# A gated cross-attention block with a quantised FFN: the FFN's second up product one slot later, its down product one slot earlier, the value projection one slot later, and the last but one entry's second up product left in place

## The chip, the cores and the metric

The kernel runs on one core of one Trainium2 chip. The metric is the device time of one execution in microseconds (us), from several runs; lower is better.

The engines are named as in the profile: PE is TensorE (matrix products), PEld its weight loads, DVE is VectorE, ACT is ScalarE, POOL is GpSimd, SP is SyncE (it only issues transfers here). Each engine executes its own instructions strictly in the order in which they are written, and waits at semaphores for the others.

## What is computed

There are B = 8 batch entries of 128 channels by 256 positions. The reference, cut to what matters:

```python
# cross attention: 16 heads of 8 channels, masked softmax over 256 source positions
q = Wq @ layernorm(x) + bq;  k = Wk @ ctx + bk;  v = Wv @ ctx + bv
dot = q_h.T @ k_h / sqrt(8);  dot = mask * dot - (1 - mask) * 1e6
x = x + tanh(g_xattn) * (softmax(dot) * mask) @ v
# FFN, 256 -> 1024 -> 256, activations rounded to 8 bits, weights to three values
h = silu(act_quant(layernorm(x)) @ weight_quant(W1).T)
x = x + tanh(g_ffn) * act_quant(h) @ weight_quant(W2).T
```

`act_quant` needs the largest absolute value of each row before it can round, so the second product of the FFN can't begin before all 1,024 columns of h are known.

## The kernel before

**Slots.** The work is a software pipeline over 64 slots, numbered s; one slot is one pair of heads of one entry, so an entry b has the 8 slots 8b to 8b+7. In a slot PE computes the scores of pair s for the exponentials (into `ps_exp`, line L1044), mixed with the scores of the pair seven slots ahead for their row maxima (into `ps_max`, L1037), and then the product of earlier probabilities with the values (`ps_pv`, L1060). ACT takes the exponential (L584), DVE takes the two row maxima (`row_max`, L752, two instructions a slot). From slot 57 on there are no row maxima left. I write S41 for the moment at which the first score product of slot 41 begins.

**Everything else hangs on the slots.** Tables give for each other step the slot in which it is written on its engine, behind the slot's own work. For entry b, `ENTRY_EVENTS` gives the distance from slot 8b: att (10) gathers the attention output on PE and divides by the sums on DVE; back (11) turns it back and adds it to x (DVE L785), and POOL normalises it to y; y_max and y_quant (14) find the largest value and round (POOL L421); y_turn (16) transposes y on PE (L1097); upa (17) and upb (19) are the two halves of the product with W1 (PE L1106), ha and hb their activation (ACT tanh L637, then DVE L800, here called silu), ra and rb their row maxima (DVE L805), h_quant (20) the scale and the rounding of h on POOL (five instructions on single columns, then L440, `hq`), h_turn (23) the transposes of h (PE L1119, ACT copy L642), down (25) the product with W2 (PE L1129, eight matmuls) and the addition to x on DVE (L850). The last entry has its own table, `LAST_EVENTS`. So three entries are under way at once: in slots 40 to 47, entry 5 is in its attention, entry 4 in att to y_max, entry 3 in its FFN.

**Inputs of the next pair of entries.** Every 16 slots k (slots 17 and 33), q (19 and 35) and v (13, 29 and 45) of two later entries are projected on PE; ACT adds the bias of k and q (L555), DVE that of v (L708), POOL masks them. `V_AT = 3` puts v at slot 16p - 3. A transpose of the negated maxima ("shift") stands in slots 1 and 5 of each eight; in slot 1 it is followed by an ACT copy (L622) and a transfer issued by ACT (L625).

**Rings of banks.** Two rings of PSUM banks tie the engines together. `ps_max` has three banks, given out in the order of `vec_order`: two for each slot's maxima, one each for v, att, back and down. `ps_exp` has two, in the order of `exp_order`: one for each slot's exponentials, one each for shift, k, q, y_turn, upa, upb and h_turn. PE may write a bank only when the user two (or three) places before it in the order has been read out. So a slot followed by one such step in `ps_exp` can't be followed by the next slot before this slot's exponential is done.

```python
elif n >= VEC: pe.wait_ge(S["vec_out"], n - VEC + 1)      # take_vec, in short
what, i = exp_order[n - 2]                                # take_exp: whose bank it was
if what == "exp": pe.wait_ge(S["exp_done"], i + 1)
elif what in ("upa", "upb"): pe.wait_ge(S["up_out"], 2 * i + 1 + (what == "upb"))
```

The events of a slot are written with the later entry first, so in slot 41 PE has shift, upa (entry 3) and down (entry 2) in this order.

Of the kernel before, what the change touches and what calls it, by code (L numbers as in the profile page):

```python
# [18 lines left out]
def gated_block(nc, x, ctx_in, mask, g_xattn, g_ffn, Wq, bq, Wk, bk, Wv, bv, W1, W2, out):  # L19
    B, C, T = x.shape  # L20
# [20 lines left out]
    with ExitStack() as ctx:  # L41
        def sb(name, shape, dt):
            return ctx.enter_context(nc.sbuf_tensor(name, shape, dt))
# [4 lines left out]
        def sem(name):  # L48
# [70 lines left out]
        hb = sb("hb", [128, FF], F32)  # L119
# [22 lines left out]

        FIRST_EVENTS = {"first2": -7, "second": -5, "first3": -3, "rows_k": -4, "rows_q": -4, "turn_v": -2, "copy_v": -2,
                        "mrow": -2, "v": -1, "clear_qk": -2, "clear_v": 2}
        V_AT = 3

        HALF_EVENTS = {"shift": 4 - AHEAD}
        ENTRY_EVENTS = {"att": 10, "back": 11, "y_max": 14, "y_quant": 14, "y_turn": 16, "upa": 17, "ha": 17, "ra": 18,
                        "upb": 19, "hb": 19, "rb": 20, "h_quant": 20, "h_turn": 23, "down": 25}

        LAST_EVENTS = {"att": 10, "back": 11, "y_max": 12, "y_turn": 12, "upa": 15, "ha": 15, "ra": 15, "upb": 15, "hb": 15,
                       "rb": 15, "h_quant": 15, "h_turn": 18, "down": 19}
# [5 lines left out]
        def events(s):  # L158

            use = [(w, n) for n in range(2 * B) for w, at in HALF_EVENTS.items() if s == HP // 2 * n + at]  # L160
            use += [(w, 0) for w, at in FIRST_EVENTS.items() if s == at]
            use += [(w, p) for p in range(1, PAIRS) for w, at in PAIR_EVENTS.items() if s == 16 * p - AHEAD + at]
            use += [("v", p) for p in range(1, PAIRS) if s == 16 * p - V_AT]
            use += [("load_w", i) for i in W_LOADS.get(s, ())]
            use += [(w[:-1], int(w[-1])) if w[-1] in "0123" else (w, 0) for w, at in W_EVENTS.items() if s == at]

            return use + [(w, b) for b in reversed(range(B)) for w, at in (LAST_EVENTS if b == B - 1 else ENTRY_EVENTS).items()
                          if s == HP * b + at]

        def beside(g):  # L170
# [6 lines left out]
        for s in range(-AHEAD, LAST):  # L177
            g = s + AHEAD
            if 0 <= s < SLOTS:
                exp_order.append(("exp", s))  # L180
            if g < SLOTS and not beside(g):
                vec_order += [("max", 2 * g), ("max", 2 * g + 1)]
            if beside(g + 1):
                exp_order.append(("max", g + 1))
            vec_order += [u for u in events(s) if u[0] in ("v", "w_total", "att", "back", "down")]
            exp_order += [u for u in events(s) if u[0] in MIX or u[0] in ("upa", "upb", "w_turn")]
# [28 lines left out]
        def _(sp):  # L215
# [66 lines left out]
            for s in range(-AHEAD, SLOTS):  # L282
                for what, n in events(s):
                    if what == "fixed":
                        fixed(n)
                    if what == "rows_k":
                        qk_to_rows("k", n)
                    if what == "rows_q":
                        qk_to_rows("q", n)
                    if what == "load_w":  # L290
                        load_weights(n)
# [932 lines left out]
```

## Time and profile before

| | |
|---|---|
| time, median of 3 runs | 215.13 us (215.07 to 215.82) |
| the profiled execution | 217.99 us, its span 216.1 us |
| mean granted TensorE clock | 0.953 |
| PE busy | 187.0 us, 87% of the span |
| DVE busy | 139.9 us, 65% |
| ACT busy | 114.0 us, 53% |
| POOL busy | 92.5 us, 43% |

The profiled execution is longer than the median run. The span runs from the first to the last instruction. In a row of the timeline the first number is the start from the start of the span, the second how long the instruction (or the group) lasted; "x8" says that eight of them are merged; what stands in brackets is the idle time of the engine before it and what ended it. Some 70 us at the start (loads, the first entries, the weights) and some 30 us at the end (the FFN of the last entries alone) have another pattern than the middle.

### The profile page before, as it was taken

What the parts mean: (1) busy time and instruction counts of PE and PEld (TensorE: products, weight loads), DVE (VectorE), ACT (ScalarE), POOL (GpSimd) and SP (SyncE); (2) the same over time, 40 slices, a digit from 0 to 9 for tenths busy, and PEclk for the clock granted to TensorE, in tenths of its full rate; (3) what the DMA queues carried; (4) which work ended last, traced back from release to release, by engine and by line L of the source; (5) the groups of instructions that cost most, each with busy time, mean ns of one, the idle gap of its engine ahead of it and who ended that gap; (6) DMA issues with size and microseconds to landing.
All of it is one profiled execution on the core that took longest, in us unless ns stands there. A gap on an engine that the chain in (4) does not pass through costs nothing.

```text
span 216.1 us, 5135 instructions
## 1 busy us (share of the span) xinstructions
PE 187.0 (87%) x1998; PEld 110.2 (51%) x1998; DVE 139.9 (65%) x276; ACT 114.0 (53%) x163; POOL 92.5 (43%) x159
## 2 busy tenths in 40 slices
PE   6886589868999799889898998898989889999764
PEld 6654334434665354545554645455555445647653
DVE  3589624565778469748975896498659772705672
ACT  2334134778158755664656456645565575573231
POOL 6496917200484626700676267006700740281250
PEclk9999557999699999999999999999999999999988
DMA  4891212780000011100000113000000000000001
GB/s 129 173 342 45 63 66 46 140 210 6 0 4 10 12 36 41 26 0 5 0 13 15 46 30 77 3 27 0 5 2 27 0 5 2 27 0 24 3 2 50
DMA packets 8408, 9.24 MB, mean 43 GB/s; under 512 B 1516, under 2 KB 6828, under 8 KB 8380
## 3 DMA queue, kind: packets, MB, share of 16 engines
q1 hardware_dynamic: 7576, 8.52, 15.3%
q10 hardware_dynamic: 808, 0.40, 0.9%
q8 instruction: 16, 0.26, 0.5%
q14 instruction: 8, 0.07, 0.1%
HBM read 5.66 MB, written 1.05 MB: 31 GB/s over the span
## 4 chain that ended last, share of the span: by engine, by line
PE 54%; DVE 16%; ACT 12%; POOL 6%; issue 5%; DMA 4%; SPq 1%; ACTq 1%; POOLq 0%; DVEq 0%
PE ps_exp L1044 27%; ACT probs L584 8%; DVE nmx L752 7%; PE ps_pv L1060 7%; PE ps_max L1129 3%; PE ps_max L1071 3%; PE ps_exp L1106 2%; PE ps_exp L916 2%; DMA q<-negm 2%; PE ps_max L1037 2%; DMA x_sb<-in_x 2%; PE ps_exp L1119 2%; DVE hb L800 2%; PE ps_exp L914 1%; DVE hs L805 1%
## 5 line engine op out<-in xcount | busy, mean ns | idle before, releaser
L752 DVE TENSOR_REDUCE nmx<-ps_max 128x2 f32<-128x512 f32 x122 | 79.6, 708 | 35.6 <-PE ps_max L1037 35.6
L584 ACT ACTIVATE probs<-ps_exp 128x1024 f32<-128x1024 f32 x64 | 65.4, 1022 | 59.9 <-PE ps_exp L1044 59.2
L1044 PE MATMUL ps_exp<-q,k 32*128 32x256 f32 x512 | 76.4, 416 | 14.7 <-DVE nmx L752 7.7
L1037 PE MATMUL ps_max<-k,q 32*128 32x256 f32 x488 | 73.0, 418 | 2.0 <-POOL q L342 1.3
L1044 PEld LDWEIGHTS ps_exp<-q,k 32*128 32x128 f32 x512 | 48.1, 193 | 37.6 <-issue 21.5
L1037 PEld LDWEIGHTS ps_max<-k,q 32*128 32x128 f32 x488 | 43.7, 193 | 3.0 <-POOL q L342 1.8
L1060 PE MATMUL ps_pv<-probs,v_aug 128*32 128x256 f32 x512 | 41.8, 399 | 0.0
L323 POOL TENSOR_SCALAR rstd<-mv 128x1 f32<-128x1 f32 (+1 forms) x13 | 2.9, 224 | 60.5 <-DVE mv L788 56.3
L800 DVE SCALAR_TENSOR_TENSOR hb<-hb,ps_exp 128x512 f32<-128x512 f32 x14 | 9.5, 680 | 19.7 <-ACT hb L637 19.5
L1060 PEld LDWEIGHTS ps_pv<-probs,v_aug 128*32 128x32 f32 x512 | 10.2, 109 | 21.5 <-issue 21.2
L402 POOL TENSOR_TENSOR qk<-qk,mask_b 128x512 f32<-128x512 f32 (+1 forms) x8 | 9.0, 1135 | 20.9 <-ACT qk L555 20.8
L637 ACT ACTIVATE hb<-ps_exp,ys 128x512 f32<-128x512 f32 x14 | 9.6, 686 | 7.4 <-PE ps_exp L1106 7.3
L446 POOL TENSOR_SCALAR w_q<-w_nat,wscale 128x1024 f16<-128x1024 f32 x4 | 4.5, 1117 | 15.5 <-DVE wscale L763 15.3
L1106 PE MATMUL ps_exp<-w1T,yT 128*128 128x512 bf16 x32 | 9.4, 380 | 1.5 <-ACT probs L584 0.9
L1129 PE MATMUL ps_max<-w2T,hT 128*128 128x256 bf16 x64 | 9.3, 294 | 1.6 <-ACT hT L642 1.6
L642 ACT ACTIVATE hT<-ps_exp 128x1024 bf16<-128x1024 f16 (+1 forms) x8 | 7.8, 970 | 4.8 <-PE ps_exp L1119 4.1
L805 DVE TENSOR_REDUCE hs<-hb 128x1 f32<-128x512 f32 x14 | 9.5, 676 | 0.0
L408 POOL TENSOR_SCALAR y<-x_sb,mv,rstd 128x256 f32<-128x256 f32 x7 | 8.8, 1256 | 0.8
L1071 PEld LDWEIGHTS ps_max<-sel,pv_sb 128*128 128x128 f32 x64 | 7.8, 191 | 2.5 <-DVE x_sb L850 2.1
L1071 PE MATMUL ps_max<-sel,pv_sb 128*128 128x72 f32 x64 | 8.8, 280 | 0.0
L1129 PEld LDWEIGHTS ps_max<-w2T,hT 128*128 128x128 bf16 x64 | 6.5, 104 | 4.3 <-issue 1.4
L324 POOL TENSOR_TENSOR rstd<-rstd,minus_half 128x1 f32<-128x1 f32 (+1 forms) x13 | 7.9, 605 | 1.1
(159 smaller groups left out, 240.3 us busy)
## 6 DMA issues: line engine op xcount, KB each, us to landing
w_nat<-in_L_ffn_W SPq DMA_DIRECT2D x8, 256.0 KB, 4.1
out<-x_sb SPq DMA_DIRECT2D x8, 128.0 KB, 1.9
c_sb<-in_ctx SPq DMA_DIRECT2D x3, 256.0 KB, 8.1
mask_b<-in_mask_Bx1x_fk SPq DMA_DIRECT2D x1, 768.0 KB, 6.3
k<-qk SPq DMA_DIRECT2D x12, 64.0 KB
q<-qk SPq DMA_DIRECT2D x12, 64.0 KB
x_sb<-in_x SPq DMA_DIRECT2D x1, 512.0 KB, 7.2
c_sb<-in_ctx ACTq DMA_DIRECT2D x2, 128.0 KB, 3.5
```

The source lines that it names most:

```text
L402: nc.gpsimd.tensor_tensor(qk[:, o, at], qk[:, o, at], mask_b[:, b0:2 * p + 2, :].rearrange("p b t -> p (b t)"), ALU.mult).then_inc(S["qk_r ...
L584: nc.scalar.activation(probs[:, s % PROBS, :], ps_exp[:, exp_at[("exp", s)] % 2, :], ACT.Exp).then_inc(S["exp_done"], 1)
L637: nc.scalar.activation((hb if i < B - 1 else hb_last)[:, at], bank[:, 0:512], ACT.Tanh, scale=ys[:, i, 3:4]).then_inc(S["tanh_done"], 1)
L752: nc.vector.tensor_reduce(max_columns(g, hh), ps_max[:, at % VEC, :].rearrange("t (c s) -> t c s", c=DC), AX_X, ALU.max, negate=True).then ...
L800: nc.vector.scalar_tensor_tensor(out=to[:, here], in0=to[:, here], scalar=1.0, in1=ps_exp[:, at % 2, 0:512], op0=ALU.add, op1=ALU.mult).th ...
L805: nc.vector.tensor_reduce(hs[:, b, 5 * half:5 * half + 1], (hb if b < B - 1 else hb_last)[:, 512 * half:512 * half + 512], AX_X, ALU.max, ...
L1037: return nc.tensor.matmul(bank[:, c * T:(c + 1) * T], at_rows(q4, b, h)[:, c * 128:(c + 1) * 128], at_rows(k4, b, h), start=True, stop=True)
L1044: return nc.tensor.matmul(bank[:, o:o + T], at_rows(k4, b, h)[:, c * 128:(c + 1) * 128], at_rows(q4, b, h), start=True, stop=True)
L1060: ins = nc.tensor.matmul(ps_pv[32 * j:32 * j + 32, 0:T], v_aug[:, b // 2 % 2, v0:v0 + 32], probs[:, g % PROBS, o:o + T], start=(half == 0 ...
L1071: ins = nc.tensor.matmul(bank[:, i * O_COLS:(i + 1) * O_COLS], pv_sb[:, f, c * 128:(c + 1) * 128], sel[:], start=True, stop=True)
L1106: ins = nc.tensor.matmul(bank[:, 0:512], yT[:, k * 128:(k + 1) * 128], w1T[:, k, 512 * half:512 * half + 512], start=(k == 0), stop=(k == ...
L1129: ins = nc.tensor.matmul(bank[:, 0:T], hT[:, c * 128:(c + 1) * 128], w2T[:, c, :], start=(c == 0), stop=(c == FC - 1))
```

## The change

Nothing is added or taken away; five numbers of the tables move, and one table is split in two.

```diff
-        V_AT = 3
+        V_AT = 2
...
         ENTRY_EVENTS = {"att": 10, "back": 11, "y_max": 14, "y_quant": 14, "y_turn": 16, "upa": 17, "ha": 17, "ra": 18,
-                        "upb": 19, "hb": 19, "rb": 20, "h_quant": 20, "h_turn": 23, "down": 25}
+                        "upb": 20, "hb": 20, "rb": 21, "h_quant": 21, "h_turn": 23, "down": 24}
+
+        NEXT_EVENTS = ENTRY_EVENTS | {"upb": 19, "hb": 19, "rb": 20, "h_quant": 20}
...
-            return use + [(w, b) for b in reversed(range(B)) for w, at in (LAST_EVENTS if b == B - 1 else ENTRY_EVENTS).items()
+            return use + [(w, b) for b in reversed(range(B)) for w, at in (LAST_EVENTS if b == B - 1 else NEXT_EVENTS if b == B - 2 else ENTRY_EVENTS).items()
```

For entries 0 to 5 the second half of the up product, its activation, its maximum and the rounding of h come one slot later on their engines; h_turn stays. The down product and its addition come one slot earlier for entries 0 to 6. v is projected in slots 14, 30 and 46. Entry 6 keeps upb, hb, rb and h_quant where they were, and entry 7 everything.

PE in slot 40, from the transpose of y (entry 3), through slot 41's scores to its other steps; before:

```order
L1097 MATMUL ps_exp<-ident,yq 128x128 x2
L1044 MATMUL ps_exp<-q,k 128x256 x2
L1037 MATMUL ps_max<-k,q 128x256 x2
L1044 MATMUL ps_exp<-q,k 128x256 x2
L1037 MATMUL ps_max<-k,q 128x256 x2
L1060 MATMUL ps_pv<-probs,v_aug 32x256 x4
L1090 MATMUL ps_exp<-ident,nmx 8x128 x2
L1106 MATMUL ps_exp<-w1T,yT 128x512 x2
L1129 MATMUL ps_max<-w2T,hT 128x256 x8
```

and with the change (all lines are two further down in the file):

```order
L1099 MATMUL ps_exp<-ident,yq 128x128 x2
L1131 MATMUL ps_max<-w2T,hT 128x256 x8
L1046 MATMUL ps_exp<-q,k 128x256 x2
L1039 MATMUL ps_max<-k,q 128x256 x2
L1046 MATMUL ps_exp<-q,k 128x256 x2
L1039 MATMUL ps_max<-k,q 128x256 x2
L1062 MATMUL ps_pv<-probs,v_aug 32x256 x4
L1092 MATMUL ps_exp<-ident,nmx 8x128 x2
L1108 MATMUL ps_exp<-w1T,yT 128x512 x2
```

The down product of entry 2 stands ahead of slot 41's scores, no longer behind its upa.

PE from the turn back of entry 4 in slot 43 to the end of slot 44's own work; before:

```order
L1079 MATMUL ps_max<-ident,attT 128x128 x2
L1106 MATMUL ps_exp<-w1T,yT 128x512 x2
L1044 MATMUL ps_exp<-q,k 128x256 x2
L1037 MATMUL ps_max<-k,q 128x256 x2
L1044 MATMUL ps_exp<-q,k 128x256 x2
L1037 MATMUL ps_max<-k,q 128x256 x2
L1060 MATMUL ps_pv<-probs,v_aug 32x256 x4
```

and with the change:

```order
L1081 MATMUL ps_max<-ident,attT 128x128 x2
L1046 MATMUL ps_exp<-q,k 128x256 x2
L1039 MATMUL ps_max<-k,q 128x256 x2
L1046 MATMUL ps_exp<-q,k 128x256 x2
L1039 MATMUL ps_max<-k,q 128x256 x2
L1062 MATMUL ps_pv<-probs,v_aug 32x256 x4
L1108 MATMUL ps_exp<-w1T,yT 128x512 x2
```

The second up product of entry 3 stands behind slot 44's scores and values, no longer ahead of them.

DVE near the end, from the maximum of entry 6's y to the attention output of entry 7; before:

```order
L792 TENSOR_REDUCE ys<-y 128x1
L800 SCALAR_TENSOR_TENSOR hb<-hb,ps_exp 128x512
L850 SCALAR_TENSOR_TENSOR x_sb<-ps_max,hs,x_sb 128x256
L774 RECIPROCAL rec<-ps_max 128x32
L776 TENSOR_TENSOR rec<-rec,mask_t 128x32
```

and with the change:

```order
L794 TENSOR_REDUCE ys<-y 128x1
L852 SCALAR_TENSOR_TENSOR x_sb<-ps_max,hs,x_sb 128x256
L802 SCALAR_TENSOR_TENSOR hb<-hb,ps_exp 128x512
L776 RECIPROCAL rec<-ps_max 128x32
L778 TENSOR_TENSOR rec<-rec,mask_t 128x32
```

The addition of entry 5's down product (x_sb) stands ahead of entry 6's first activation (hb), which is now the last instruction before the reciprocal that begins entry 7's attention output.

## Rows read from the trace of the kernel before

**Rows 1.** The page: the chain that ended last, by engine.
```profile
PE 54%; DVE 16%; ACT 12%; POOL 6%; issue 5%; DMA 4%; SPq 1%; ACTq 1%; POOLq 0%; DVEq 0%
```

**Rows 2.** Waits of PE, 78 to 190 us: total us, times, longest.
```profile
PE ps_exp L1044 <- DVE nmx L752: 4.9, 13, 0.5
```

**Rows 3.** Timeline of PE, slots 40 to 43: start, duration, operation, [idle before].
```profile
134.28 0.48 PE L1044 MATMUL ps_exp<-q,k 32*128 32x256 f32 x2
...
135.93 0.28 PE L1097 MATMUL ps_exp<-ident,yq 128*128 128x128 f16 x2
136.53 0.48 PE L1044 MATMUL ps_exp<-q,k 32*128 32x256 f32 x2 [0.31 <-ACT probs L584]
...
139.23 1.04 PE L1129 MATMUL ps_max<-w2T,hT 128*128 128x256 bf16 x8
140.19 0.48 PE L1044 MATMUL ps_exp<-q,k 32*128 32x256 f32 x2
...
143.09 0.48 PE L1044 MATMUL ps_exp<-q,k 32*128 32x256 f32 x2
```

**Rows 4.** Timeline of DVE between slots 41 and 42.
```profile
141.27 0.48 DVE L850 SCALAR_TENSOR_TENSOR x_sb<-ps_max,hs,x_sb 128x256 f32<-128x256 f32 x1
141.66 1.28 DVE L752 TENSOR_REDUCE nmx<-ps_max 128x2 f32<-128x512 f32 x2
```

**Rows 5.** Timeline of ACT in slot 41.
```profile
138.89 0.36 ACT L622 ACTIVATE negm<-ps_exp 8x256 f32<-8x256 f32 x1
...
139.94 0.69 ACT L637 ACTIVATE hb<-ps_exp,ys 128x512 f32<-128x512 f32 x1 [0.70 <-PE ps_exp L1106]
```

**Rows 6.** Timeline of ACT in slot 33, where k is projected.
```profile
118.15 0.69 ACT L555 ACTIVATE qk<-ps_exp,biases 128x512 f32<-128x512 f32 x1 [0.70 <-PE ps_exp L916]
```

**Rows 7.** Timeline of PE: the starts of slots 34 to 37.
```profile
119.34 0.48 PE L1044 MATMUL ps_exp<-q,k 32*128 32x256 f32 x2
...
122.03 0.48 PE L1044 MATMUL ps_exp<-q,k 32*128 32x256 f32 x2
...
125.63 0.48 PE L1044 MATMUL ps_exp<-q,k 32*128 32x256 f32 x2 [0.17 <-issue]
...
127.68 0.48 PE L1044 MATMUL ps_exp<-q,k 32*128 32x256 f32 x2 [0.34 <-DVE nmx L752]
```

**Rows 8.** Timeline of DVE in slot 35.
```profile
123.69 1.28 DVE L752 TENSOR_REDUCE nmx<-ps_max 128x2 f32<-128x512 f32 x2
```

**Rows 9.** Timeline of PE: the starts of slots 28 to 32.
```profile
103.10 0.48 PE L1044 MATMUL ps_exp<-q,k 32*128 32x256 f32 x2 [0.36 <-DVE nmx L752]
...
105.28 0.48 PE L1044 MATMUL ps_exp<-q,k 32*128 32x256 f32 x2 [0.46 <-DVE nmx L752]
...
108.13 0.48 PE L1044 MATMUL ps_exp<-q,k 32*128 32x256 f32 x2
...
110.19 0.48 PE L1044 MATMUL ps_exp<-q,k 32*128 32x256 f32 x2 [0.35 <-DVE nmx L752]
...
112.48 0.48 PE L1044 MATMUL ps_exp<-q,k 32*128 32x256 f32 x2
```

**Rows 10.** Timeline of DVE in slot 29.
```profile
105.64 0.67 DVE L805 TENSOR_REDUCE hs<-hb 128x1 f32<-128x512 f32 x1
```

**Rows 11.** Timeline of POOL in slots 30 to 32.
```profile
108.22 1.11 POOL L440 TENSOR_SCALAR hq<-hb,hs 128x1024 f16<-128x1024 f32 x1
...
111.06 0.23 POOL L412 TENSOR_SCALAR ys<-ys 128x1 f32<-128x1 f32 x1 [0.32 <-DVE ys L792]
...
112.04 0.48 POOL L421 TENSOR_SCALAR yq<-y,ys 128x256 f16<-128x256 f32 x1
```

**Rows 12.** Timeline of DVE near the end, entries 6 and 7.
```profile
197.03 0.69 DVE L800 SCALAR_TENSOR_TENSOR hb<-hb,ps_exp 128x512 f32<-128x512 f32 x1 [6.66 <-ACT hb L637]
...
198.03 0.36 DVE L774 RECIPROCAL rec<-ps_max 128x32 f32<-128x32 f32 x1
```

**Rows 13.** Windows: PE, PEld, DVE, ACT, POOL busy, clock, DMA, GB/s.
```profile
55.00:59.00 4.00, 4.00 (x33) 2.06 (x36) 2.94 (x6) 1.02 (x1) 2.23 (x2) 0.58 0.00 0
```

## The prediction

> **What bounds the kernel now.** I read the chain that ended last first: PE carries 54% of it, DVE 16%, ACT 12% [rows 1]. PE is the frame, but not alone: in the middle it still waits, thirteen times for DVE's row maxima, 4.9 us in all, 0.5 us at the longest [rows 2]. So I went through PE's timeline slot by slot, and asked at each start of a slot what held it. A slot's own work ends about 1.65 us after its start (the transpose of y begins 1.65 us behind S40) [rows 3]. Three things stretch a slot beyond that:
>
> - *No step in it:* the next slot waits for DVE's first row maximum, 2.06 us after the start (slot 30) [rows 9].
> - *One step in a `ps_exp` bank:* the next slot waits for this slot's exponential, 2.25 us (slot 40) [rows 3]. PE has some 0.3 us to spare there.
> - *Much PE work:* slot 41 with shift, upa and down takes 3.66 us, of which down is 0.96 us, from 139.23 to 140.19 [rows 3].
>
> The step from slot 42 to 43 (2.90 us) is DVE's: its row maxima of slot 42 begin at 141.66 and end at 142.94, and S43 is 143.09 [rows 3, 4]. I take 0.15 us for such a handing over.
>
> **The change part by part.**
>
> *Down into slots 24, 32, 40, 48 and 56.* The slot then holds 1.65 + 0.20 (transpose of y; its 0.28 in the row include the overlap with what follows) + 0.96 = 2.81 us of PE work against the 2.25 it lasts: the 0.3 us of cover are gone, and 0.56 us are left over, five times: **+2.80 us**.
>
> *Slots 25, 41 and 49 without down.* PE is free at 2.70 us behind the start (139.23), and the exponentials' bank of the next slot, which the shift used, is read out at 138.89 + 0.36, 2.72 us behind it [rows 3, 5]. So slot 42 could start 0.86 us earlier. But DVE holds slot 43: ACT's tanh of upa starts only at 139.94, behind ACT's copy and its transfer issue [rows 5], which nothing in the change moves; DVE then does silu, the addition of the down product (begun at 141.27) and the maxima of slot 42 (141.66) [rows 4]. Only the addition goes, 0.39 us. S43 comes 0.39 us earlier, three times. In slot 33, which also projects k, slot 34 must wait for ACT's bias, 118.15 + 0.69 and a handing over of 0.1: 118.94 instead of 119.34, 0.40 us [rows 6, 7]. Slot 17 has no down before. Sum: **-1.57 us**.
>
> *Slots 19 and 35, q without upb.* S36 is 125.63, as slot 36 needs the bank of q; with upb gone from between, it needs one that has long been read. What is left is the third bank of `ps_max`: the maxima of slot 35 end at 123.69 + 1.28 = 124.97, so S36 is 125.12, 0.51 us earlier [rows 7, 8]. Slot 36 takes the upb, and with it the 2.25 us of a slot with one bank, against 2.05 before, 0.20 us more. Two pairs: **-0.62 us**.
>
> *Slots 28, 44 and 52.* Slot 27's kind, with the turn back, is held by DVE, whose row maxima release S28 after a wait of 0.36 us [rows 9]; taking upb out of it frees nothing. Slot 28 goes from 2.18 to 2.25 us: **+0.21 us**.
>
> *v, from slots 29 and 45 into 30 and 46.* Slot 29 lasts 2.85 us, slot 30 2.06 [rows 9]. Without v slot 29 takes 2.25, with it slot 30 takes 1.65 + 1.0 = 2.65: **0**. If one of the two keeps its length it is 0.6 us either way. In slots 13 and 14 the first v stands among the transposes of the weights; I have no row for it and take 0 as well, with the same 0.6 us either way.
>
> *h later.* This is the costly one. Behind S of slot 4 of the eight, upb now begins at 1.65, takes 0.45 (upa: from the exponential's release at 2.25 to down at 2.70), then come tanh 0.69 [rows 5] and silu 0.69 [rows 12], with two short handings over: 3.65 us. The row maxima of slot 5 can only begin then (1.28 us), and rb behind them, 4.8 us behind S28, which is 2.55 behind S29. Before it began at 105.64, 0.36 behind S29 [rows 9, 10]. So h_quant on POOL starts 2.2 us later, and h_turn has not moved. POOL's `hq` ended at 108.22 + 1.11 = 109.33, 4.05 us behind S29 [rows 9, 11]; it will be 6.25, and 6.40 on PE. PE is there at 2.25 + 2.06 + 1.65 = 5.96 in entries without v: it waits 0.44 us in slots 23, 39 and 55, **+1.32 us**. Behind h_turn stand the next slot's scores, so all engines wait. With v in slot 30 or 46 PE arrives at 6.55 and does not wait.
>
> *y later, with v.* In slots 30 and 46 POOL does hq, masks v (until 111.06 - 0.32 = 110.74), then rounds y, until 112.04 + 0.48 = 112.52 [rows 11]. The 0.32 us of waiting for DVE would vanish (to 0.1): 7.0 us behind S29, plus the 2.2 is 9.2, and 9.35 on PE. PE wants y at 2.25 + 2.65 + 2.29 + 1.65 = 8.84 (2.29 is slot 31, 110.19 to 112.48 [rows 9]). It waits 0.51 us in slots 32 and 48: **+1.02 us**.
>
> *The end.* Slots 57 to 63 have no row maxima; there slot 58 starts earlier and entry 5's upb later by the same 0.9 us, so POOL's chain and y_turn in slot 64 stay. But down now stands between y_turn and upa of entry 6 in slots 64 and 65, and so that entry's silu, which began at 197.03, comes 0.96 later, 197.99 to 198.6; behind it on DVE stands the reciprocal of the last entry's attention, which began at 198.03 [rows 12]. All that follows hangs on it: **+0.5 us**.
>
> Sum: 2.80 - 1.57 - 0.62 + 0.21 + 0 + 1.32 + 1.02 + 0.5 = **+3.66 us**. On the profiled execution's 217.99 us that is 221.65. The median of the runs is 2.86 us below that execution, and I carry the sum over: 215.13 + 3.66 = **218.8 us**, 1.7% more. A measurement of this kernel tells about 0.5% (1.1 us) from no change.
>
> **Bounds.** The terms of PE work (2.80, 0.21, 0.5) are sure to some 0.15 us each. Of the waits, 2.34 us in five places rest on a shift of 2.2 us against cover of 1.7 to 1.9. If POOL gets there 0.5 us earlier they are nothing, and the sum is +1.3, 216.4 us; if it is 0.3 us later all are 0.3 longer and slots 31 and 47 wait 0.15 too, +1.8, 220.6 us.
>
> **Rivals.**
>
> *The waits do not come.* For it: POOL's spans are rough, and the chain from upb to hq is one that I put together. Against: each link has its row. Time 216.4 us, or down to 215.7 if the end hides its 0.5 us and a little more is gained; that is "no change" for its lower part. Chance 0.18.
>
> *DVE is what bounds slots 2 to 6 of each eight, and all that is taken from them counts: faster.* The place is DVE from slot 41's silu to slot 44's row maxima. Taken away there are the addition (0.39 us), silu of upb (0.69) and rb (0.67), 1.75 us an entry, 8.75 us in five entries in place of my 1.98 net: 3.66 + 1.98 - 8.75 = -3.1, 212.0 us. It decides from 1.34 us an entry on: (3.66 + 1.98 + 1.1) / 5. For it speaks that the releases of S28, S29 and S31 come from DVE's row maxima [rows 9]. Against it, that slot 44 gets its own silu back and a step in `ps_exp`, whose 2.25 us is longer than what DVE needs. Chance 0.09.
>
> *The clock falls.* From 55 to 59 us the granted clock was 0.58 on average, at the 1.2 GHz level for most of it, with PE busy for all of the 4 us [rows 13]. PE had done less before, waiting for the sums of the weights. With new waits in the middle one such fall would cost up to 4 x 0.42 = 1.7 us: 220.5 us. Against it: the waits are 0.4 to 0.5 us each, as long as those that PE has now at the full clock [rows 2]. The Trainium skill (TensorE: Matmul & The Clock Gate, "HAM oscillation") describes a kernel in which waits between bursts of products bring the clock down each time; by that rule each of the five places could pay, 3.66 + 5 x 1.7 = 12.2 us, 227 us. The waits that it tells of are longer than those here, so it moves little. Chance 0.04.
>
> **Numbers.** The forecast, with at least three of the five waits, has 0.69; the three rivals have 0.18, 0.09 and 0.04. Half of the first rival lies within 0.5% (below 216.2). So faster 0.10, same 0.12, slower 0.78. The range leaves out the faster case and the clock's: 215.8 to 220.4 us.
>
> **What would show it.** Right: S41 - S40 and its like at 2.8 us; S43 - S41 at 6.17 instead of 6.56; DVE between silu and the maxima of slot 42 without x_sb; PE's L1121 in slots 23, 39 and 55 with idle time before it released by POOL `hq`, and L1099 in slots 32 and 48 by POOL `yq`; PE's busy time unchanged at 187 us. Wrong: no wait before h_turn (then the chain from upb to hq is shorter than I have it); S43 - S41 well below 6 us (then DVE did not hold it); a clock below 1.0 in the middle.

## The result and the profile after

| | before | after |
|---|---|---|
| median, 6 runs each | 215.69 us (215.07 to 216.92) | 219.48 us (217.88 to 221.26) |
| ratio after / before | | 1.013 (1.0085 to 1.0175) |
| profiled execution, its span | 217.99, 216.1 us | 217.88, 216.0 us |
| mean granted TensorE clock | 0.953 | 0.984 |
| PE, DVE, ACT, POOL busy | 187.0, 139.9, 114.0, 92.5 us | 181.4, 140.1, 114.0, 93.1 us |

The change makes the kernel slower, by 1.3% (0.85 to 1.75%). One run of after, the 221.26, was disturbed and is left out of the ratio.

The two profiled executions are equally long, and whoever compares only them sees no change. The clock hides it: these are the windows of before (columns as in [rows 13]).

```profile
20.00:40.00 20.00, 16.77 (x134) 8.61 (x134) 10.12 (x18) 7.41 (x10) 12.52 (x14) 0.66 0.30 64
...
60.00:190.00 130.00, 118.51 (x1408) 66.97 (x1400) 92.79 (x175) 77.75 (x105) 54.97 (x93) 1.00 0.07 17
209.00:213.00 4.00, 3.49 (x22) 2.66 (x23) 1.90 (x6) 0.61 (x2) 0.98 (x1) 0.57 0.11 37
```

And those of after:

```profile
20.00:40.00 20.00, 16.08 (x152) 8.32 (x152) 10.95 (x20) 8.94 (x13) 12.13 (x14) 0.83 0.36 80
55.00:59.00 4.00, 2.99 (x46) 1.38 (x38) 3.54 (x9) 1.97 (x2) 2.14 (x5) 1.00 0.00 0
60.00:190.00 130.00, 116.54 (x1378) 65.29 (x1388) 90.96 (x171) 77.09 (x104) 53.65 (x90) 1.00 0.07 17
209.00:213.00 4.00, 2.40 (x23) 1.83 (x24) 2.77 (x9) 1.60 (x2) 0.99 (x1) 1.00 0.09 31
```

In three stretches before was partly at the 1.2 GHz level and after less or not at all. PE's busy time is 5.6 us smaller, with the same products, for two reasons: the clock, and 14 matmul records that the trace of after lacks (1,984 of 1,998). Experiment 6, with all 1,998 records and a mean clock of 0.981, has 184.5 us. From 60 to 190 us both have the full clock, so there the starts of the slots can be compared one by one. I write the length of slot n for S(n+1) - Sn:

| slots | before | after | difference | forecast |
|---|---|---|---|---|
| 24, 40, 56 (y_turn, down) | 2.25 | 2.73 | +0.49 each | +0.56 |
| 32, 48 (the same, wait for y) | 2.25 | 3.17 | +0.92 each | +1.07 |
| 25+26, 41+42, 49+50 | 6.56 | 6.17 | -0.39 each | -0.39 |
| 33+34 | 7.30 | 6.85 | -0.45 | -0.40 |
| 19+20, 35+36 (q, upb) | 5.65 | 5.33 | -0.32 each | -0.31 |
| 27+28, 43+44, 51+52 | 5.06 | 4.99 | -0.07 each | +0.07 |
| 29 to 31, 45 to 47 (v) | 7.20, 7.21 | 7.29 | +0.09, +0.08 | 0 |
| 23, 39, 55 (h_turn) | 2.29 | 2.64 | +0.35 each | +0.44 |
| **S17 to S57** | **105.74** | **107.82** | **+2.08** | **+3.16** |
| slots 13 to 16 (first v) | 11.51 | 11.63 | +0.12 | 0 |
| S57 to the last addition | 35.41 | 34.98 | +0.64, see below | +0.5 |

The last line holds the clock of 209 to 213 us: from the reciprocal at 198.03 to the last addition before takes 15.44 us, in after 14.37, with the same instructions. Without these 1.07 us before has 34.34, and after 0.64 more. (The run of experiment 3, whose end is that of before and has the full clock, takes 34.34 outright.) The change is worth 2.08 + 0.12 + 0.64 = 2.84 us, 1.3% of 215.69, as the ratio says. S17 came 1.75 us earlier in after (70.57 against 72.32). That is not the clock alone: in the stretches with the lower clock before takes 1.6 us more from S1 to S4 and 0.8 from S11 to S13, after is 0.4 us ahead at S1 already, and it gives 0.93 us back in slot 7, where PE waits 1.88 us for a transfer (`q<-negm`) against 0.94 in before. These 1.75 us and the 1.07 at the end are together 2.82, and nothing of the change is left in the span.

The timeline of PE in slots 23 and 24 of after (answering to [rows 3]):

```profile
87.07 0.48 PE L1046 MATMUL ps_exp<-q,k 32*128 32x256 f32 x2 [0.35 <-DVE nmx L754]
...
89.17 0.61 PE L1121 MATMUL ps_exp<-ident,hq 128*128 128x128 f16 x8 [0.39 <-POOL hq L442]
89.71 0.48 PE L1046 MATMUL ps_exp<-q,k 32*128 32x256 f32 x2
...
91.35 0.29 PE L1099 MATMUL ps_exp<-ident,yq 128*128 128x128 f16 x2
91.48 1.04 PE L1131 MATMUL ps_max<-w2T,hT 128*128 128x256 bf16 x8
92.44 0.48 PE L1046 MATMUL ps_exp<-q,k 32*128 32x256 f32 x2
```

S23 is 87.07. The transposes of h could begin at 88.72, 1.65 us behind it, when the slot's own work ends; PE stands idle for 0.39 us until POOL's rounding releases them at 89.17. Slot 24, from 89.71, ends with the down product, and PE has no idle time at all in it. In slots 31 and 32, the same view:

```profile
110.89 0.48 PE L1046 MATMUL ps_exp<-q,k 32*128 32x256 f32 x2
...
112.97 0.27 PE L1099 MATMUL ps_exp<-ident,yq 128*128 128x128 f16 x2 [0.37 <-POOL yq L423]
113.10 1.03 PE L1131 MATMUL ps_max<-w2T,hT 128*128 128x256 bf16 x8
114.06 0.48 PE L1046 MATMUL ps_exp<-q,k 32*128 32x256 f32 x2
```

Here it is y that is late. Why, POOL's timeline of after shows (answering to [rows 11]):

```profile
106.95 0.38 POOL L436 TENSOR_SCALAR hs<-hs,ys 128x1 f32<-128x1 f32 x1 [2.43 <-DVE hs L807]
...
108.75 1.12 POOL L442 TENSOR_SCALAR hq<-hb,hs 128x1024 f16<-128x1024 f32 x1
...
110.23 1.04 POOL L382 TENSOR_TENSOR v_aug<-v_aug,mask_s 128x512 f32<-128x512 f32 x1
111.36 0.23 POOL L414 TENSOR_SCALAR ys<-ys 128x1 f32<-128x1 f32 x1
111.68 0.57 POOL L415 TENSOR_TENSOR ys<-ys,minus_one 128x1 f32<-128x1 f32 x1
112.34 0.48 POOL L423 TENSOR_SCALAR yq<-y,ys 128x256 f16<-128x256 f32 x1
```

From the rounding of h on POOL has hardly a pause: hq, the scale's last step, v's mask, y's scale, yq. `hq` ends at 109.87, 6.27 us behind S29 (103.60); the forecast was 6.25. DVE's timeline shows why it begins so late (answering to [rows 10], 105.64 there):

```profile
104.36 0.69 DVE L802 SCALAR_TENSOR_TENSOR hb<-hb,ps_exp 128x512 f32<-128x512 f32 x1 [0.51 <-ACT hb L639]
104.97 1.28 DVE L754 TENSOR_REDUCE nmx<-ps_max 128x2 f32<-128x512 f32 x2
106.16 0.68 DVE L807 TENSOR_REDUCE hs<-hb 128x1 f32<-128x512 f32 x1
```

The row maximum of h begins 2.56 us behind S29 instead of 0.36.

The page's chain moves accordingly, from PE 54% and POOL 6% [rows 1] to:

```profile
PE 39%; DVE 20%; POOL 14%; ACT 11%; issue 9%; DMA 4%; ACTq 1%; SPq 1%; POOLq 0%; DVEq 0%
```

### The profile page after: what moved, and what is told of

Read it like the earlier page. It is cut to its first block, busy times and chain, and to the rows that moved or that the text cites. A ratio compares the mean times of both kernels' runs of the same rounds, so it can differ in the third digit from the quotient of the medians.

```text
span 216.0 us, 5121 instructions
## 1 busy us (share of the span) xinstructions
PE 181.4 (84%) x1984; PEld 106.9 (49%) x1998; DVE 140.1 (65%) x276; ACT 114.0 (53%) x163; POOL 93.1 (43%) x159
## 3 DMA queue, kind: packets, MB, share of 16 engines
HBM read 5.66 MB, written 1.05 MB: 31 GB/s over the span
## 4 chain that ended last, share of the span: by engine, by line
PE 39%; DVE 20%; POOL 14%; ACT 11%; issue 9%; DMA 4%; ACTq 1%; SPq 1%; POOLq 0%; DVEq 0%
PE ps_exp L1046 17%; DVE nmx L754 9%; PE ps_pv L1062 5%; ACT probs L586 3%; PE ps_max L1131 3%; POOL hq L442 3%; ACT hb L639 3%; DVE hs L807 3%; DVE hb L802 3%; DMA q<-negm 2%; PE ps_exp L918 2%; PE ps_max L1073 2%; POOL hs L438 2%; DMA x_sb<-in_x 2%; PE ps_exp L1121 2%
## 5 line engine op out<-in xcount | busy, mean ns | idle before, releaser
L1046 PE MATMUL ps_exp<-q,k 32*128 32x256 f32 x512 | 74.0, 406 | 15.0 <-DVE nmx L754 8.7
L1039 PE MATMUL ps_max<-k,q 32*128 32x256 f32 x488 | 70.6, 407 | 1.7 <-POOL q L344 1.3
L1046 PEld LDWEIGHTS ps_exp<-q,k 32*128 32x128 f32 x512 | 46.4, 188 | 36.1 <-issue 19.9
L1039 PEld LDWEIGHTS ps_max<-k,q 32*128 32x128 f32 x488 | 42.6, 188 | 2.7 <-POOL q L344 1.8
L1062 PE MATMUL ps_pv<-probs,v_aug 128*32 128x256 f32 x512 | 40.9, 391 | 0.0
L852 DVE SCALAR_TENSOR_TENSOR x_sb<-ps_max,hs,x_sb 128x256 f32<-128x256 f32 x8 | 3.9, 484 | 10.3 <-PE ps_max L1131 10.3
L1131 PE MATMUL ps_max<-w2T,hT 128*128 128x256 bf16 x64 | 8.3, 272 | 1.6 <-ACT hT L644 1.6
L1108 PE MATMUL ps_exp<-w1T,yT 128*128 128x512 bf16 x18 | 6.3, 379 | 3.8 <-ACT probs L586 1.8
L436 POOL TENSOR_SCALAR hs<-hs,ys 128x1 f32<-128x1 f32 x7 | 2.7, 382 | 14.1 <-DVE hs L807 14.1
```

The costliest lines, as they stand in the source:

```text
L1039: return nc.tensor.matmul(bank[:, c * T:(c + 1) * T], at_rows(q4, b, h)[:, c * 128:(c + 1) * 128], at_rows(k4, b, h), start=True, stop=True)
L1046: return nc.tensor.matmul(bank[:, o:o + T], at_rows(k4, b, h)[:, c * 128:(c + 1) * 128], at_rows(q4, b, h), start=True, stop=True)
L1062: ins = nc.tensor.matmul(ps_pv[32 * j:32 * j + 32, 0:T], v_aug[:, b // 2 % 2, v0:v0 + 32], probs[:, g % PROBS, o:o + T], start=(half == 0 ...
L1131: ins = nc.tensor.matmul(bank[:, 0:T], hT[:, c * 128:(c + 1) * 128], w2T[:, c, :], start=(c == 0), stop=(c == FC - 1))
```

## The experiments

All ratios are against runs of the kernel before on the same chip (medians 216.28 to 216.62 us there). The time of an edit is also read from the starts of the slots, which tells 0.1 us.

**1. The down product alone.**

```diff
-                        "upb": 19, "hb": 19, "rb": 20, "h_quant": 20, "h_turn": 23, "down": 25}
+                        "upb": 19, "hb": 19, "rb": 20, "h_quant": 20, "h_turn": 23, "down": 24}
```

> The kernel before with only down (and its addition) one slot earlier. If the terms add up: slots 24, 32, 40, 48 and 56 each +0.49 us (PE overflows the 2.25 us), slots 25/26, 41/42 and 49/50 -0.39 and 33/34 -0.45, no wait before h_turn or y_turn, the end +0.6; in all 2.45 - 1.62 + 0.6 = +1.4 us over before. Rival (the slack of slot 24 really held, and the cost seen in the changed kernel came with the later h): slots 24, 40, 56 stay at 2.25 to 2.4 us, in all -1 us.

Measured: 216.09 us (10 runs), ratio 0.9985 (0.9944 to 1.0025). Slots 24, 32, 40, 48 and 56 last 2.73 (+0.49), the pairs behind them lose 0.40 to 0.45, and S17 to S57 is 0.42 longer; from S57 to the end it is 0.24 shorter, since slot 57, without its down, gives back 0.88, and down ahead of entry 6's upa on PE takes 0.64 of it again. In all +0.2 us. So the move of the down product costs a fifth of a microsecond, not 1.4. Two things were missing in the expectation: slot 57's own saving, and 0.14 us in each of slots 27, 43 and 51. The start behind them hangs on row maxima that now come earlier: in before DVE's reciprocal of slot 26 stood 1.33 us behind the maxima ahead of it, just at the end of PE's gather (100.12 and 100.09), and here, where the gather no longer stands behind a down product, it is 1.19.

**2. The second up product alone** (down and v stay).

```diff
-                        "upb": 19, "hb": 19, "rb": 20, "h_quant": 20, "h_turn": 23, "down": 25}
+                        "upb": 20, "hb": 20, "rb": 21, "h_quant": 21, "h_turn": 23, "down": 25}
+
+        NEXT_EVENTS = ENTRY_EVENTS | {"upb": 19, "hb": 19, "rb": 20, "h_quant": 20}
...
```

> The kernel before with only the second up product, its activation, maximum and rounding one slot later (entries 0 to 5). My theory: slots 19/20 and 35/36 -0.32 us each, slots 27/28, 43/44, 51/52 -0.07 each, wait before h_turn in slots 23, 39, 55 of 0.35 us, and before the transpose of y in slots 32 and 48 of 0.35 to 0.45 us, released by POOL; in all -0.85 + 1.05 + 0.8 = +1.0 us. Rival (the waits need the down product in slot 24 or v in slot 30): no wait in any of the five, in all -0.85 us.

Measured: 219.91 us (4 runs), ratio 1.0163 (1.0103 to 1.0224). The q slots give their 0.32, slots 23, 39 and 55 wait as in after (2.63), y_turn in slots 32 and 48 does not wait. But slots 31 and 47 last 3.44 instead of 2.29. PE there, in this kernel:

```profile
112.30 0.61 PE L1121 MATMUL ps_exp<-ident,hq 128*128 128x128 f16 x8 [1.18 <-POOL hq L442]
```

and POOL ahead of it:

```profile
108.21 1.04 POOL L382 TENSOR_TENSOR v_aug<-v_aug,mask_s 128x512 f32<-128x512 f32 x1 [2.88 <-DVE v_aug L710]
109.24 0.38 POOL L436 TENSOR_SCALAR hs<-hs,ys 128x1 f32<-128x1 f32 x1
...
111.04 1.11 POOL L442 TENSOR_SCALAR hq<-hb,hs 128x1024 f16<-128x1024 f32 x1
```

DVE in the same place:

```profile
107.37 0.69 DVE L710 TENSOR_TENSOR v_aug<-ps_max,bv_b 128x512 f32<-128x512 f32 x1 [0.30 <-PE ps_max L920]
107.98 0.68 DVE L807 TENSOR_REDUCE hs<-hb 128x1 f32<-128x512 f32 x1
```

With v still in slot 29, it now stands ahead of h twice. On DVE the addition of v's bias comes before the row maximum of h and waits for PE's product, so that the maximum begins 3.56 us behind S29 instead of after's 2.56: 1.00 us. It ends at 108.66, and by then POOL, idle for 2.88 us waiting for v, has begun v's mask, which lasts until 109.25 and costs h's scale another 0.47 us (4.82 behind S29, after 3.35: 1.47 in all). So two thirds of the delay are DVE's and one third POOL's. S17 to S57 is 3.10 longer, and the end 0.99: about +4.1 us, where I had expected 1.0. The three waits of 0.34 and these two of 1.15 are 3.3 of the 3.74 us that are to be explained (3.10, and the 0.64 that q's slots gave). So the late up product is the costly part, and alone it costs more than in the whole change.

**3. v alone.**

```diff
-        V_AT = 3
+        V_AT = 2
```

> The kernel before with only v one slot later. Theory: slots 29/30 and 45/46 +0.07 us each, slots 13 to 16 +0.1, nothing else; +0.2 us in all, which the times can't tell from none. Rival (the value projection in its new slot delays POOL's rounding of y): a wait before the transpose of y in slots 32 and 48, +0.5 us or more each.

Measured: 216.78 us (10 runs), ratio 1.0005 (0.9972 to 1.0039). Slots 29+30 and 45+46 are 0.07 longer, 13 to 16 0.12: +0.3 us in all, near enough to nothing.

**4. v back in its slot, the rest of the change kept.**

```diff
-        V_AT = 2
+        V_AT = 3
```

> The changed kernel with v back in slots 29 and 45. In the run with only the later upb POOL masked v ahead of the scale and rounding of h, and h_turn of slots 31 and 47 waited 1.15 us. Theory (v's move pays back a part of what the later upb costs): slots 31 and 47 at 3.44 us instead of 2.31, slots 32 and 48 at 2.73 instead of 3.17; in all about +1.3 us on the changed kernel, 2% or more over before. Rival (v's move is neutral, as it is alone): within 0.3 us of the changed kernel.

Measured: 220.3 us (4 runs), ratio 1.0158 (1.0112 to 1.0203). Slots 31 and 47 last 3.44 again, 32 and 48 only 2.74, and S17 to S57 is 109.23, 1.41 more than after. That confirms what run 2 showed: v's move, worth nothing by itself, saves 1.4 us of what the late up product costs, because it takes v's addition out of the way of h's maximum on DVE and v's mask out of the way of h's scale on POOL (the row maximum of h begins 3.56 us behind S29 here too, its scale 4.83), and puts the mask in the way of y's.

**5. Half of h's rounding on DVE** (after, entries 0 to 5; the wait for h is to become shorter).

```diff
-                nc.gpsimd.tensor_scalar(hq[:], hb[:], at[3], ROUND, ALU.mult, ALU.add).then_inc(S["hq_ready"], 1)
+                o = FF // 2 if b < B - 2 else 0
+                nc.gpsimd.tensor_scalar(hq[:, o:], hb[:, o:], at[3], ROUND, ALU.mult, ALU.add).then_inc(S["hq_ready"], 1)
...
+                        nc.vector.tensor_scalar(hq[:, 0:512], hb[:, 0:512], hs[:, i, 3:4], ROUND, ALU.mult, ALU.add).then_inc(S["hq_half"], 1)
```

> The changed kernel, with half of the rounding of h (512 columns) moved from POOL to DVE for entries 0 to 5; POOL's last instruction of the chain falls from 1.1 to about 0.56 us. If POOL's chain is what h_turn and the transpose of y wait for: the waits of 0.35 us in slots 23, 39 and 55 and of 0.43 in 32 and 48 go (h_turn and y_turn find their inputs 0.2 and 0.1 us early), in all -1.9 us against the changed kernel. Rival (the wait is for the whole chain from upb, and DVE's half only comes when its row maxima let it): slots 23, 39, 55 stay near 2.64 us, and slot 23's maxima begin later, in all 0 to +1 us.

Measured: 218.12 us (10 runs), ratio 1.0085 (1.0044 to 1.0125). Less slow than after, but by less than half of what was expected: S17 to S57 is 0.63 us shorter than after's, and from S57 to the last addition 0.23. POOL in slot 23 and, in the second row, DVE beside it, in this kernel:

```profile
89.45 0.98 POOL L445 TENSOR_SCALAR hq<-hb,hs 128x512 f16<-128x512 f32 x1
```

```profile
89.39 0.49 DVE L898 TENSOR_SCALAR hq<-hb,hs 128x512 f16<-128x512 f32 x1
```

POOL needs 0.98 us for half the columns, and 1.12 for all of them in after. In slot 31 of the same kernel DVE began only at 111.05, and POOL has:

```profile
110.17 0.69 POOL L445 TENSOR_SCALAR hq<-hb,hs 128x512 f16<-128x512 f32 x1
```

So beside DVE's rounding the same instruction lasts 0.29 us longer. The Trainium skill (SBUF — State Buffer, "SBUF: two separate sides") says that the two engines share a pair of ports, and that a DVE instruction in a two-port mode or with two SBUF inputs and one of GpSimd exclude each other from it, the later one blocking until the earlier is done. The trace agrees in kind: it shows a slowdown, of 0.29 us in some 0.43 us of common time. No run here shows the lock itself, nor in which mode DVE's instruction ran. DVE also had to begin its own part behind other work: slots 26, 42 and 50 became 0.06 us longer and slot 37, whose end waits for row maxima, 0.25. That is 0.4 us of the expected gain.

**6. A quarter of the rounding on ACT instead** (after, entries 0 to 5; the same edit with 256 columns and `nc.scalar.activation(..., ACT.Copy, bias=ROUND, scale=hs)`).

> The changed kernel with a quarter of the rounding of h (256 columns) done by ACT instead of POOL for entries 0 to 5. When DVE took half, POOL's half still took 0.98 us while DVE's ran beside it, and 0.69 us when it mostly did not. Theory (POOL and DVE hold each other up when both round, ACT and POOL don't): POOL's 768 columns take 0.84 us, h_turn waits 0.1 us in slots 23, 39, 55 and y_turn 0.15 in 32 and 48; in all -1.2 to -1.4 us against the changed kernel. Rival (POOL slows for any second reader of h): POOL's 768 columns take 1.0 us or more, the waits hardly change.

Measured: 217.94 us (10 runs), ratio 1.0063 (1.0031 to 1.0094). S17 to S57 is 106.79, 1.03 us less than after, and the end behind S57 is 0.30 shorter: 1.3 in all, as expected. The timelines of POOL and of ACT in slot 23 of this kernel:

```profile
88.12 0.91 POOL L445 TENSOR_SCALAR hq<-hb,hs 128x768 f16<-128x768 f32 x1
```

```profile
88.06 0.51 ACT L615 ACTIVATE hq<-hb,hs 128x256 f16<-128x256 f32 x1 [0.63 <-POOL hs L440]
```

The 0.91 us for 768 columns lie on the line through 0.69 for 512 and 1.12 for 1,024: ACT does not hold POOL up. Taking 0.21 us from POOL's rounding shortened slots 23, 39 and 55 by 0.25 and slots 32 and 48 by 0.21. The waits are set by POOL's chain, and ACT's half microsecond costs little (slots 26, 42 and 50 are 0.06 longer).

**7. Entry 6 late too** (after without the split table).

```diff
-            return use + [(w, b) for b in reversed(range(B)) for w, at in (LAST_EVENTS if b == B - 1 else NEXT_EVENTS if b == B - 2 else ENTRY_EVENTS).items()
+            return use + [(w, b) for b in reversed(range(B)) for w, at in (LAST_EVENTS if b == B - 1 else ENTRY_EVENTS if b == B - 2 else ENTRY_EVENTS).items()
```

> The changed kernel with entry 6's second up product, activation, maximum and rounding one slot later as well. Theory: behind it then stands y_turn of the last entry, PE reaches this upb only about 205 us into the span, POOL's rounding of entry 6's h ends about 3 us later, and with it h_turn of entry 6 and the last entry's rounding, which writes the same buffer; in all +1.5 to +2.5 us against the changed kernel. Rival (the end is bound by the last entry's chain alone): 0 to +0.3 us, or a gain of up to 0.6 as DVE reaches the last entry's y earlier.

Measured: 222.3 us (4 runs), ratio 1.0264 (1.0226 to 1.0303). From S63 to the last addition 25.55 us against after's 21.99: 3.56 more. A part of this is the clock, as the last of these rows of PE shows:

```profile
206.51 0.59 PE L1108 MATMUL ps_exp<-w1T,yT 128*128 128x512 bf16 x2 [0.58 <-ACT yT L632]
...
211.61 0.61 PE L1121 MATMUL ps_exp<-ident,hq 128*128 128x128 f16 x8 [1.90 <-POOL hq L442]
...
213.42 1.86 PE L1131 MATMUL ps_max<-w2T,hT 128*128 128x256 bf16 x8 [1.21 <-ACT hT L644]
```

and POOL:

```profile
208.54 0.38 POOL L436 TENSOR_SCALAR hs<-hs,ys 128x1 f32<-128x1 f32 x1 [5.21 <-DVE hs L807]
...
210.34 1.12 POOL L442 TENSOR_SCALAR hq<-hb,hs 128x1024 f16<-128x1024 f32 x1
```

Entry 6's second up product falls in among the last entry's FFN, where no slots are left to hide its chain, and the last entry's h_turn stands behind entry 6's. The down product in the last row takes 1.86 us where after has 1.03, for from 213 to 216 us the granted clock was 0.50 here and 1.00 in after. Up to the start of that product the stretch is 2.64 us longer (21.41 us behind S63 against 18.77). So the exemption is worth some 2.6 us at the same clock, a little above the expected 1.5 to 2.5 and about as much as the whole change costs; the other 0.9 us are this execution's clock.

**8. Can the down product be made to pay?** The kernel before, with DVE's addition of down ahead of silu in the same slot (entries 0 to 4), and entry 4's down in slot 56, where no maxima follow.

```diff
+            return use + [(w, b) for b in reversed(range(B)) for w, at in (LAST_EVENTS if b == B - 1 else ENTRY_EVENTS | {"down": 24} if b == B - 4 else ENTRY_EVENTS).items()
...
+            def add_first(todo):
+                # the addition of a down product ahead of the activation of the same slot
+                return sorted(todo, key=lambda e: 0 if e[0] == "down" else 1) if ADD_FIRST(todo) else todo
...
-                for what, i in events(s):
+                for what, i in add_first(events(s)):
```

> The kernel before with two edits: DVE adds the down product ahead of the activation of upa in the same slot (entries 0 to 4), where it waited for ACT; and only entry 4's down is one slot earlier, in slot 56, as slot 57 has no row maxima. Upb, v and the other down products stay. Theory: slots 25/26, 41/42 at 6.35 us instead of 6.56 (then PE's work), slot 33 as before, slot 56 +0.49, slot 57 -0.88; in all -0.2 x 3 - 0.4 = -1.0 us, 0.5% faster than before. Rival (the silu starts later by as much as the addition takes): slots 25/26 and 41/42 unchanged, in all -0.4 us.

Measured: 215.54 us (12 runs), ratio 0.9969 (0.9932 to 1.0007); by the slots 0.35 us shorter, of the 1.0 expected. DVE in slots 25 to 27 of this kernel:

```profile
99.09 0.48 DVE L850 SCALAR_TENSOR_TENSOR x_sb<-ps_max,hs,x_sb 128x256 f32<-128x256 f32 x1 [1.27 <-PE ps_max L1136]
99.49 0.68 DVE L800 SCALAR_TENSOR_TENSOR hb<-hb,ps_exp 128x512 f32<-128x512 f32 x1
100.12 1.29 DVE L752 TENSOR_REDUCE nmx<-ps_max 128x2 f32<-128x512 f32 x2
101.69 0.36 DVE L774 RECIPROCAL rec<-ps_max 128x32 f32<-128x32 f32 x1 [0.28 <-PE ps_max L1078]
```

The maxima of slot 26 come earlier and slot 26 is 0.21 shorter, but behind them the reciprocal now waits 0.28 us for PE's gather, and slot 27 is 0.20 longer. What DVE gains in one slot it waits for in the next. Only slots 56 and 57 pay, 0.49 against 0.88. The sum is the rival's 0.4, though not in its way: it expected slots 25 and 26 unchanged.

**9. The parts that pay, each with its cover.** The kernel before, with the late up product for entries 0 and 2 only (their upb leaves a q slot), a quarter of their rounding on ACT, and down in slot 24 for entries 0, 2, 3 and 4.

```diff
+        LATE_UPB = ENTRY_EVENTS | {"upb": 20, "hb": 20, "rb": 21, "h_quant": 21, "hq_d": 22, "down": 24}
...
-            return use + [(w, b) for b in reversed(range(B)) for w, at in (LAST_EVENTS if b == B - 1 else ENTRY_EVENTS).items()
+            return use + [(w, b) for b in reversed(range(B)) for w, at in (LAST_EVENTS if b == B - 1 else LATE_UPB if b in (0, 2) else ENTRY_EVENTS | {"down": 24} if b in (3, 4) else ENTRY_EVENTS).items()
```

> The kernel before with those moves alone that paid in the slot table: the later upb for entries 0 and 2 (whose slot 19 or 35 projects q), a quarter of their rounding on ACT, and down one slot earlier for entries 0, 2, 3 and 4. v and all else stays. Theory (the costs and gains of single slots add up): -0.32 x 2 for q's slots, +0.09 x 2 for h_turn, about -0.05 each for three down products, -0.39 for entry 4's; in all -1.0 us, 0.5% faster than before. Rival (the gains are given back in later slots, as with the addition ahead of the silu): 0 to -0.4 us.

Measured: 215.44 us (12 runs), ratio 0.9968 (0.994 to 0.9997), against a median of 216.28 for before. The slots: 19+20 and 35+36 give 0.32 each; slots 23 and 39 wait 0.08; down in slots 24, 40 and 48 comes out even (slots 24 to 27 take 11.70 us, before 11.69). S17 to S57 is 105.81, 0.07 more than before, with slot 56 lengthened by 0.49; slot 57 gives back 0.88, and from S57 to the last addition it is 33.39 us against 34.34. In all -0.9 us, near the expected -1.0, 0.4%; the ratio says 0.3%, and its interval ends just below 1. It is the one kernel here whose interval lies below 1, and only barely.

## Why the prediction was right, and where its terms were off

**The sign and the mechanism** held. Of the things that were named to look for, nearly all came: slots of 2.73 with down, S43 - S41 at 6.17 as forecast, h_turn in slots 23, 39 and 55 waiting for POOL's hq, y_turn in slots 32 and 48 waiting for POOL's yq, and a full clock from 60 to 190 us. PE's busy time is not 187 but 181.4, since before had more low clock and the trace of after lacks 14 records.

**Waits before h_turn**, forecast 3 x 0.44, measured 3 x 0.35. The wait itself was forecast right: the transposes begin 6.42 us behind S21 (forecast 6.40) where they could have begun at 5.97 (forecast 5.96). What was off is what it costs: behind the wait the next slot begins 0.54 us after the transposes, without it 0.64, so 0.10 us of the 0.45 come back. Experiment 6 shows that this is POOL's chain: 0.21 us off it took 0.25 off the slot. The rival that the waits do not come is refuted.

**Waits before y_turn**, 2 x 0.51, measured 2 x 0.43 (0.92 less down's 0.49). The transpose begins 9.37 us behind S29 (forecast 9.35), but PE is there at 8.94 and not at 8.84, since slot 30 with v lasts 2.73 us and not 2.65. Experiments 2 and 4 show whose they are: with v back they vanish, and h_turn in slots 31 and 47 waits 1.15 instead.

**Down in slots with y_turn**, 5 x 0.56, measured 5 x 0.49 (2.25 to 2.73). The 0.20 us for the transpose of y was too much: it begins 1.64 us behind S24, and down 0.13 us later.

**What the slots behind give back**, -1.57, measured -1.63. It was read off one chain, silu and addition on DVE, and experiment 1 gives the same 0.39 to 0.45.

**Slots 27+28, 43+44, 51+52**, forecast +0.21 in all, measured -0.21. Slot 28's +0.07 is there, but slot 27 is 0.14 shorter, in experiment 1 too, which moves down alone. The step that failed is "slot 27's kind is held by DVE, taking upb out frees nothing": true of upb, but the down product moved away two slots before had held PE's gather and with it DVE's reciprocal and the maxima behind it.

**v**, forecast 0, measured +0.09 and +0.08, and +0.12 in slots 13 to 16.

**The end**, +0.5, measured +0.64: reciprocal and S57 are 20.61 us apart instead of 19.97. The silu ahead of it waits 1.26 us for ACT, behind an addition that is done long before:

```profile
196.65 0.48 DVE L852 SCALAR_TENSOR_TENSOR x_sb<-ps_max,hs,x_sb 128x256 f32<-128x256 f32 x1 [6.06 <-PE ps_max L1131]
198.40 0.69 DVE L802 SCALAR_TENSOR_TENSOR hb<-hb,ps_exp 128x512 f32<-128x512 f32 x1 [1.26 <-ACT hb L639]
199.00 0.35 DVE L776 RECIPROCAL rec<-ps_max 128x32 f32<-128x32 f32 x1
```

So PE's order set it (down ahead of upa), as forecast, and not DVE's. The silu begins 1.04 us later behind S57 than in before (20.01 against 18.97), and the reciprocal only 0.64, since the addition no longer stands between them.

**The sum** was +3.66 and is +2.84. Of the 0.8 us too much, waits are 0.4 (1.32 + 1.02 forecast, 1.05 + 0.87 measured, 0.42 less), down 0.35, slots 27, 43 and 51 0.4, and v and the end take 0.4 back. The predicted time, 218.8 us, lies below the measured median of 219.48 although the sum was too large: the median of before in six runs was 0.56 us above the one used, and the medians lie 3.79 us apart, more than the 2.84 of the slots (the ratio's interval, 1.8 to 3.8 us, allows for both). That it came so near is partly luck; the better test is the difference, term by term.

**The rivals.** That DVE bounds the middle, so that all that is taken from it counts, is refuted by experiment 8: the 0.21 us that slot 26 gained by less work ahead of its maxima were waited for one slot later, and by the change itself, which gives S43 only the 0.39 us of the addition. The clock did not fall between 60 and 190 us with five waits of 0.35 to 0.43 us, nor with those of 1.15 us in experiment 2 (1.00 in that stretch). So the rule of the Trainium skill (TensorE: Matmul & The Clock Gate, "HAM oscillation") that waits between bursts bring the clock down has no case in the middle, where the prediction asked for it. Near the end the clock did fall behind waits, in before and in experiment 7; see the last section.

**What the parts are worth.** From S17 to S57 the three parts alone are +0.42, +3.10 and +0.15, 3.67 together; the whole is 2.08. The difference of 1.6 is nearly all v: its move costs 0.15 alone and saves 1.41 within the change (experiment 4). The prediction's terms have down at 2.80 and 0.5 against 1.57, 1.7 us net; alone it costs 0.2, and the late up product nearly all. Why that costs so much while v stays was not foreseen in experiment 2's expectation: one slot later, the maximum and the scale of h fall behind v's addition on DVE and its mask on POOL.

## What to carry to other kernels

When a step is moved later in a schedule of strict queues, its whole chain across the engines must be followed to the first step that was not moved, and at each engine one must ask what stands ahead of it in that queue and what that waits for: v's addition ahead of h on DVE (1.00 us) and its mask ahead of h on POOL (0.47) made a wait of 1.15 us where there had been none. Two moves that each look neutral or bad can belong together, so what they are worth is told by running each alone and each left out. And where executions of one kernel differ by 1% through the clock, compare starts of the same step in stretches with the same granted clock, not spans.

## What the runs showed of the hardware

- Executions differ by where and how long the granted clock is at the 1.2 GHz level. In the two profiled ones it was 0.66 (before) and 0.83 (after) from 20 to 40 us, 0.58 and 1.00 from 55 to 59, and 0.57 and 1.00 from 209 to 213; the slots in these stretches took before 1.6, 0.8 and 1.07 us more (the first perhaps not by the clock alone: the runs of experiments 1, 4 and 5, with 0.66 too, took 1.1 to 1.3 us more than after there). Runs of the kernel before alone have mean clocks from 0.952 to 0.992.
- Near the end the fall came behind waits of PE, but the waits alone do not decide it. Before was busy for 2.37 of the 4 us ahead of 209 and then fell; after did the same work from 206 to 210 us, 2.35 of 4, and kept 1.00. In experiment 7 PE was busy for 1.32 us from 209 to 213, and then the clock was 0.50 for 3 us. What else decides it can't be told here.
- POOL rounds 512, 768 and 1,024 columns in 0.69, 0.91 and 1.12 us, and 512 in 0.98 us when DVE rounds 512 at the same time. The kernel before does the same near its end:

```profile
209.52 0.98 POOL L427 TENSOR_SCALAR hq<-hb_last,hs 128x512 f16<-128x512 f32 x1 [1.92 <-DVE hs L832]
```

  with DVE's half at 209.46, and in experiment 7, where POOL's began 0.34 us behind DVE's, it took 0.70.
- ACT beside POOL costs POOL nothing that shows (0.91 us for 768 columns).
